# First feed-forward as 39 gathered tiles with added rows, beside the threshold search

### What is the reference?

```python
def _layernorm(x, axis=-1, eps=1e-05):
    m = jnp.mean(x, axis=axis, keepdims=True)
    v = jnp.var(x, axis=axis, keepdims=True)
    return (x - m) / jnp.sqrt(v + eps)

def _L0_ffn_ref(x, gate_weight, W1, b1, W2, b2, Ws1, bs1, Ws2, bs2):
    B, SEQ, D, E, F = (4, 128, 128, 8, 512)
    CAPACITY = 2
    Bb, s, Dd = x.shape                                  # 4, 512, 128
    Ee = gate_weight.shape[0]                            # 8
    xf = x.reshape(-1, Dd)
    S = xf.shape[0]                                      # 2048
    logits = xf @ gate_weight.T
    scores = jax.nn.softmax(logits, axis=-1).T
    k = S * CAPACITY                                     # 4096 of 16384 (expert, token) scores
    vals, idx = jax.lax.top_k(scores.reshape(-1), k)
    eidx = idx // S
    tidx = idx % S
    gate = jnp.zeros((Ee, S), x.dtype).at[eidx, tidx].add(vals)
    h = jax.nn.gelu(jnp.einsum('sd,edf->esf', xf, W1) + b1[:, None, :], approximate=True)
    y = jnp.einsum('esf,efd->esd', h, W2) + b2[:, None, :]
    out = jnp.einsum('es,esd->sd', gate, y)
    shared = jax.nn.gelu(xf @ Ws1 + bs1, approximate=True) @ Ws2 + bs2
    out = out + shared
    return out.reshape(Bb, s, Dd)

# reference(): six residual steps, each on _layernorm(x)
    x = x + _L0_attn_ref(...)     # 16 heads of 8, rotary, softmax over 512 keys
    x = x + _L0_xattn_ref(...)    # 16 heads, 77 context rows, masked
    x = x + _L0_ffn_ref(...)      # the feed-forward above
    x = x + _L1_attn_ref(...)     # 16 heads of queries, one key and value head
    x = x + _L1_xattn_ref(...)    # 8 heads of 64, keys and values from the context
    x = x + _L1_ffn_ref(...)      # 8 experts, the 2 best of each token, and a shared MLP
```

### What does the change do?

FFN0 becomes sparse in the manner of FFN1, by the same steps (`gathered`, `rup`, `rdown`), which get the phase as an argument. Its dense experts go; the shared MLP stays. After the search, `choose` and four steps `placea` to `placed` count the chosen tokens of each expert, and 13 `list` steps of three tiles each find the token of every slot. Rows of `tokens0` carry the 8 gates of the token behind its 128 features; ScalarE scales each result by its gate, and GpSimd adds it into one of three DRAM arrays (`sums`) by an indirect DMA with an add; tile i waits for the store of tile i - 3. The arrays are cleared at the start of the kernel. After the last tile, `sum` loads the three arrays back and adds them to x, batch by batch; SELF1's first norm, projections and lead stand behind it. GpSimd's splitting of expert weights moves out of FFN0: both layers' weights are split and stored in `halves` during SELF0, CROSS0 and SELF1. `yk` and `yv` stand in the rounds of the search, with one step of the shared MLP each.

```diff
 TILES = (TOPK + E * (P - 1)) // P
 LAG = 3
-NW, NG, NY, NR, NX = 3, 16, 8, 4, 4
+NW, NG, NY, NR, NX = 3, 14, 8, 4, 4
+CHUNK = 3
+CHUNKS = TILES // CHUNK
...
 
...
-        units = ([(e, tb) for e in range(E - 1) for tb in range(B)]
-                 + [(e, tb) for tb in range(B) for e in (E - 1, E)])
...
-        put("logits", FFN1, h=1)
...
+        put("soft", ph)
+        side = [(("gT", ph, 0), 1)]
         for tb in range(B):
-            side += [(("bias", FFN1, tb), 1)] + ([(("gT", FFN1, tb + 1), 1)] if tb + 1 < B else [])
+            side += [(("bias", ph, tb), 1)] + ([(("gT", ph, tb + 1), 1)] if tb + 1 < B else [])
+        lists = []
+        if ph == FFN0:
+            context = cross1_context()
+            for k in BITS:
+                put("bit", k)
+                put("bsum", k, h=1)
+                for x, h in context[:1]:
+                    put(*x, h=h)
+                context = context[1:]
+                put("passed", k)
+                for x in shared[:1]:
+                    put(*x)
+                shared = shared[1:]
+            put("choose", h=1)
+            for x in ("a", "b", "c", "d"):
+                put("place" + x, h=1)
+            lists = [("list", c) for c in range(CHUNKS)]
+            for x in lists[:AHEAD // CHUNK]:
+                put(*x, h=1)
+            lists = lists[AHEAD // CHUNK:]
+        else:
+            put("top2")
+            put("rank", h=1)
+            put("inverse", h=1)
+            for x in shared[:2 * FT]:
+                put(*x)
+            shared = shared[2 * FT:]
         extra = [(x, 0) for x in shared]
-        put("gathered", 0, h=1)
+        put("gathered", ph, 0, h=1)
         for i in range(TILES + LAG):
             if i % 2 == 0 and i + 2 < TILES:
-                put("gathered", i // 2 + 1, h=1)
+                put("gathered", ph, i // 2 + 1, h=1)
...
+                put(*lists[0], h=1)
+                lists = lists[1:]
             if i < TILES:
-                put("rup", i)
+                put("rup", ph, i)
             if i >= LAG:
-                put("rdown", i - LAG)
-            if i % 4 == 3 and side:
+                put("rdown", ph, i - LAG)
+            if (i % 4 == 3 if ph == FFN1 else i % 2) and side:
                 put(*side[0][0], h=side[0][1])
                 side = side[1:]
...
-    left = ffn(FFN0, cross0_tail, self_head(SELF1) + self1_lead)
-    run(merge(self1, left, 4))
+    ffn(FFN0, cross0_tail)
+    put("sum", 0)
+    run(norm(SELF1, 0))
+    later = [x for b in range(1, B) for x in [(("sum", b), 0)] + norm(SELF1, b)]
+    run(merge(self_head(SELF1) + self1_lead, later, 2))
+    run(self1)
     run(merge(cross1_steps, self1_tail, 4))
-    ffn_sparse(cross1_tail)
+    ffn(FFN1, cross1_tail)
+    for b in range(B):
+        put("final", b)
     return steps
 
...
+        tokens0 = nc.dram_tensor("tokens0", (NT * P, ROW0), F32).ap()
         tokens1 = nc.dram_tensor("tokens1", (NT * P, D), F32).ap()
-        halves = nc.dram_tensor("halves", (E, 2, P, 2, F), F16).ap()
+        halves = nc.dram_tensor("halves", (2, E, 2, P, 2, F), F16).ap()
+        sums = [nc.dram_tensor(f"sums{k}", (NT * P + P, D), F32).ap() for k in range(NSUM)]
         routed = nc.dram_tensor("routed", (3 * NT * P + TILES * P, D), F32).ap()
 
...
+        gathered = on_words[:, 4 * S:4 * S + NG * ROW0].rearrange("p (n d) -> p n d", n=NG)
         xgh = ch[:].rearrange("p a s -> p (a s)").rearrange("p (n s) -> p n s", n=NX)
         xgl = cl[:].rearrange("p a s -> p (a s)").rearrange("p (n s) -> p n s", n=NX)
         ry = rope[:].rearrange("p a s -> p (a s)").rearrange("p (n d) -> p n d", n=NY)
 
         back = [part.rearrange("p (k t d) -> p k t d", k=2, t=QT) for part in
...
+            def load_back0(b):
+                for k in range(NSUM):
+                    sp.dma_start(back0[b][:, k], sums[k][b * S:(b + 1) * S].rearrange("(t p) d -> p t d", p=P))\
+                        .then_inc(sem(f"back0_loaded{b}{k}"), 16)
 
             load_pack(1)
-            load_expert(0)
+            for k in range(NSUM):
+                zero_row = a["zq"][0, 0:2 * D].bitcast(F32).partition_broadcast(NT * P + P)
+                sp.dma_start(sums[k], zero_row).then_inc(sem("sums_cleared"), 16)
...
-                    b = args[1]
+                if kind == "xT" and args[0] in (FFN0, FFN1):
+                    ph, b = args
+                    rows = tokens1 if ph == FFN1 else tokens0[:, 0:D]
                     sp.wait_ge(sem("xn_ready"), done(*key))
-                    sp.dma_start(tokens(tokens1.rearrange("(b s) d -> b s d", b=B), b), xn[:, nth[key] % 2])\
...
+                if key == ("choose",):
+                    sp.wait_ge(sem("gates_listed"), 1)
+                    sp.dma_start(tokens0[:, D:ROW0].rearrange("(t p) e -> p t e", p=P), gate_rows[:])\
+                        .then_inc(sem("gates_stored"), 16)
+                if key in (("placed",), ("inverse",)):
+                    ph = FFN0 if key == ("placed",) else FFN1
+                    if ph == FFN0:
+                        sp.wait_ge(sem("st_filled"), at["sc", CROSS0, B * G - 1, 0, J - 1]["st"] + 1)
+                    sp.wait_ge(sem("halves_stored"), 16 * 4 * E * (LAYER[ph] + 1))
+                    sp.wait_ge(sem("experts_known"), LAYER[ph] + 1)
                     for i in range(NW):
-                        load_routed(i)
-                if kind == "rup" and args[0] + NW < TILES:
-                    sp.wait_ge(sem("st_filled"), routed_up(args[0]))
-                    load_routed_first(args[0] + NW)
...
+                if key == ("sum", 0):
+                    for i in range(TILES - NY, TILES):
+                        row_stored(sp, FFN0, i)
+                    for b in range(B):
+                        load_back0(b)
                 if key == ("mT", SELF0, 2):
...
+            PREPARE_AT = {("mT", SELF0, 6): (0, 1), ("mT", SELF0, 10): (2, 3), ("mT", SELF0, 13): (4,), ("mT", CROSS0, 2): (5,),
+                          ("mT", CROSS0, 6): (6,), ("mT", CROSS0, 10): (7,), ("mT", CROSS0, 13): (8,),
+                          ("mT", SELF1, 1): (9,), ("mT", SELF1, 2): (10, 11), ("mT", SELF1, 6): (12,),
+                          ("mT", SELF1, 10): (13, 14), ("mT", SELF1, 12): (15,), ("mT", SELF1, 14): (16, 17)}
+
+            def prepare(n):
+                ly, e = divmod(n, E + 1)
+                to = 1 - ly if e else ly
+                if n:
+                    pool.wait_ge(sem("halves_low"), 2 * n)
+                if e != 1 and n:
+
+                    pool.wait_ge(sem("halves_stored"), 16 * 4 * (ly * E + max(e - 1, 0)))
+                if ly and not e:
+
+                    pool.wait_ge(sem("mx_filled"), routed_down(FFN0, TILES - 1))
                 if not e:
                     for half in (0, 32):
-                        eng.dma_start(w1f[half:half + E, :], a["b1r"]).then_inc(sem("b1_loaded"), 16)
-                    pool.wait_ge(sem("b1_loaded"), 32)
+                        eng.dma_start(w1f[half:half + E, :], a["b1r"][ly]).then_inc(sem("b1_loaded"), 16)
+                    pool.wait_ge(sem("b1_loaded"), 32 * (ly + 1))
+                    pool.wait_ge(sem("rstd_ready"), finished["ln"])
+                    pool.wait_ge(sem("cl_ready"), finished["proj"])
                     high = w2f[:].bitcast(F16)[:, 0:F]
                     eng.tensor_copy(b1r[0:E, :], w1f[0:E, :]).then_inc(sem("bias_split"), 1)
                     eng.tensor_copy(high[32:32 + E, :], w1f[32:32 + E, :]).then_inc(sem("bias_split"), 1)
-                    pool.wait_ge(sem("bias_split"), 2)
+                    pool.wait_ge(sem("bias_split"), 3 * ly + 2)
                     eng.tensor_tensor(b1r[32:32 + E, :], w1f[32:32 + E, :], high[32:32 + E, :], ALU.subtract)\
                        .then_inc(sem("bias_split"), 1)
-                    pool.wait_ge(sem("bias_split"), 3)
-                eng.dma_start(w1f[:], a["w1"][1, e + 1]).then_inc(sem("expert_loaded"), 16)
-                eng.dma_start(w2f[:], a["w2"][1, e + 1]).then_inc(sem("expert_loaded"), 16)
-                pool.wait_ge(sem("expert_loaded"), 32 * (e + 1))
-                eng.tensor_copy(w1h[:, 0, :], w1f[:]).then_inc(sem("halves_high"), 1)
-                eng.tensor_copy(w2h[:, 0, :], w2f[:]).then_inc(sem("halves_high"), 1)
-                pool.wait_ge(sem("halves_high"), 2 * e + 1)
-                eng.tensor_tensor(w1l[:, 0, :], w1f[:], w1h[:, 0, :], ALU.subtract).then_inc(sem("halves_low"), 1)
-                pool.wait_ge(sem("halves_high"), 2 * e + 2)
-                eng.tensor_tensor(w2l[:, 0, :], w2f[:], w2h[:, 0, :], ALU.subtract).then_inc(sem("halves_low"), 1)
-                pool.wait_ge(sem("halves_low"), 2 * e + 2)
-                for second, low, half in ((0, 0, w1h), (0, 1, w1l), (1, 0, w2h), (1, 1, w2l)):
-                    eng.dma_start(halves[e, second, :, low], half[:, 0, :]).then_inc(sem("halves_stored"), 16)
-
...
+            def gather(ph, i):
```

(161 more changed lines are left out.)

392 lines of the change are left out of this document (217 added, 175 removed).

### What does the profiler show before the change?

How to read it: one execution, slowest core, us unless ns; L and a number is a source line. 1 busy time by engine, 2 the same in 40 slices (tenths; PEclk the granted TensorE clock), 3 DMA queues, 4 the chain that set the end, 5 groups by cost and what they waited for, 6 DMA issues and landing times.

```text
span 1173.8 us, 23962 instructions
## 1 busy us (share of the span) xinstructions
PE 982.1 (84%) x8098; PEld 520.0 (44%) x8098; DVE 784.8 (67%) x1869; ACT 703.1 (60%) x1277; POOL 348.4 (30%) x375
## 2 busy tenths in 40 slices
PE   3989888898899778899997889898888999739872
PEld 1122222223455356677763322222224777529871
DVE  3777789873445567777676778778846565585544
ACT  1366676767666657578873478677774443615551
POOL 5100302030100535356643261205240000017772
PEclk8586799979999979899998789899999999859997
DMA  7030102001110000001101022112110000017875
GB/s 226 1 96 9 55 11 72 20 1 33 50 32 15 19 10 19 11 28 28 28 12 46 14 87 68 37 51 86 51 55 1 1 10 19 10 64 227 275 240 181
DMA packets 50441, 67.47 MB, mean 57 GB/s; under 512 B 6646, under 2 KB 33559, under 8 KB 50132
## 3 DMA queue, kind: packets, MB, share of 16 engines
q1 hardware_dynamic: 44948, 52.40, 14.7%
q0 software_dynamic: 5376, 13.54, 3.6%
HBM read 49.20 MB, written 17.24 MB: 57 GB/s over the span
## 4 chain that ended last, share of the span: by engine, by line
PE 54%; DVE 14%; issue 5%; ACT 4%; DMA 3%; POOL 2%; SPq 1%; POOLq 0%; DVEq 0%; ACTq 0%
PE pv L1408 8%; PE mx L1354 5%; PE small L1282 4%; PE small L1284 4%; PE small L1283 4%; DVE mneg L1709 4%; PE mx L1282 3%; PE mx L1284 3%; PE mx L1283 3%; PE small L1384 3%; PE small L1415 1%; DVE xn L1667 1%; PE small L1443 1%; PE mx L1503 1%; PE pv L1405 1%
## 5 line engine op out<-in xcount | busy, mean ns | idle before, releaser
L1164 ACT ACTIVATE pt<-small 128x512 f32<-128x512 f32 (+1 forms) x608 | 330.2, 598 | 182.7 <-PE small L1384 111.2
L1709 DVE TENSOR_REDUCE mneg<-mx 128x1 f16<-128x512 f32 x512 | 322.9, 685 | 84.6 <-PE mx L1354 82.9
L1354 PE MATMUL mx<-ks,qs 32*128 32x512 f16 x512 | 136.9, 423 | 49.4 <-DVE mneg L1709 31.3
L1408 PE MATMUL pv<-pt,va 128*32 128x512 f32 x1024 | 156.0, 685 | 3.0 <-ACT pt L1164 2.8
L1214 ACT ACTIVATE pt<-small,b 128x512 f32<-128x512 f32 x160 | 109.8, 688 | 75.1 <-PE small L1284 67.7
L1354 PEld LDWEIGHTS mx<-ks,qs 32*128 32x128 f16 x512 | 32.0, 92 | 232.8 <-issue 210.7
L1384 PE MATMUL small<-qm,ks 32*128 32x512 f16 x512 | 128.4, 413 | 7.2 <-ACT pt L1164 7.1
L992 POOL TENSOR_TENSOR rstd<-veps,minus_half 128x4 f32<-128x4 f32 x24 | 24.7, 1030 | 365.1 <-DVE veps L1656 365.1
L779 POOL TENSOR_TENSOR cross<-pt,cross 128x512 f16<-128x512 f32 x54 | 63.8, 1184 | 74.1 <-ACT cross L1087 43.9
L1282 PE MATMUL mx<-w2h,cross 128*128 128x128 f16 x432 | 80.6, 223 | 2.7 <-DVE mneg L1709 1.7
L1006 POOL TENSOR_TENSOR cl<-cf,ch 128x512 f16<-128x512 f32 (+1 forms) x21 | 23.9, 1140 | 198.2 <-ACT ch L1087 198.2
(11 more groups left out here) (303 smaller groups left out, 2307.4 us busy)
## 6 DMA issues: line engine op xcount, KB each, us to landing
ks<-halves SPq DMA_DIRECT2D x26, 256.0 KB
qs<-halves SPq DMA_DIRECT2D x26, 256.0 KB
qs<-planes SPq DMA_DIRECT2D x48, 128.0 KB, 2.2
planes<-ch SPq DMA_DIRECT2D x40, 128.0 KB, 2.4
w1f<-halves SPq DMA_DIRECT2D x13, 256.0 KB
w2f<-halves SPq DMA_DIRECT2D x13, 256.0 KB
w1f<-in_w SPq DMA_DIRECT2D x10, 256.0 KB, 2.6
w2f<-in_w SPq DMA_DIRECT2D x10, 256.0 KB, 2.6
```

Of the source, the lines that this page charges most:

```text
L1164: eng.activation(pt[0:rows, t % NPT, :], small[0:rows, score_bank[u], :], ACT.Exp, scale=scale)\
L1354: mm(mx[:, u % NMX, :], qs[r, slot_of[ph, n], tile(qt)], ks[r, ks_slot[ph, n], :], start=True, stop=True)\
L1408: last = mm(out, vals, pt[:, t, :], start=kt == 0, stop=kt == QT - 1)
L1709: eng.tensor_reduce(mneg[:, n % 2, qt, r:r + 1], mx[:, u % NMX, :], AX.X, ALU.max, negate=True)\
```

### What were the times without the change?

| | |
|---|---|
| median of 3 runs | 1180.07 us (1170.36 to 1183.91) |
| profiled execution, its own time | 1175.63 us |
| its span in the trace | 1173.8 us |
| TensorE matmul busy | 982.1 us (84%) |
| VectorE busy | 784.8 us (67%) |
| ScalarE busy | 703.1 us (60%) |
| GpSimd busy | 348.4 us (30%) |
| mean granted TensorE clock | 0.907 |
| bytes moved by DMA | 67.47 MB |

### What was predicted before the run?

TensorE bounds the dense first feed-forward, but only the stretch behind the search shrinks: its serial replacement totals 157 us, a draw; the lead gains 10, splitting wins 2, clearing and competing splitting lose 4. Forecast 1172 us, range 1142 to 1210.

### What happened to the run time?

The edit cost 10.5% of the run time.

The kernel became slower: 1301.22 us (median of 4 runs, 1294.32 to 1302.63) against 1175.21 us before (1168.91 to 1183.91), a ratio of 1.1055 with a 95% interval of 1.0961 to 1.1148. The prediction was 1172 us, range 1142 to 1210.

The account below looks back on a forecast made before the run.

Parts of the forecast that it names:

- the clears: Kernel start: clearing three arrays delays the first loads, and weight splitting competes in the first two attentions; estimated 4 us lost.
- the tiles: First feed-forward: 39 tiles, estimated 88 us against 92 us in the last phase, with less for TensorE, more for VectorE.
- its own handshake: Threshold search: bound by VectorE and TensorE exchanging; with shared steps and context projections as filling still ends near 470 us.
- The strongest rival: Tiles: adding stores land at 9 us, not 4.9; phase 29 us more, kernel about 1201 us; slower by over 1%: 0.31.
- Choosing, placing and the first lists: Behind the search: about 120 VectorE instructions at 0.22 us and some eight exchanges with TensorE, estimated 33 us.
- From the last tile to the start of the sum: After the tiles: the last store, the load back and the start of the sum, 13 us.
- the first query stack: Before the second self-attention: sum, norm, projection and query stack, estimated 23 us.
- The lead: Second self-attention's start: alone on VectorE, with three more norms and sums, 32 us instead of 42, a gain of 10.
- Weight splitting in the first two attentions: GpSimd's splitting leaves the first feed-forward, an estimated 2 us won, but competes in the first two attentions.

### Why was the prediction wrong?

**Main cause: the clears.** Just ahead of the kernel's first stores three DRAM arrays are filled with zeros, each by a copy that reads one and the same 512-byte row 2176 times. The prediction put this clearing, together with GpSimd's weight splitting, at 4 us. The kernel's first row maximum came 88.6 us later (114.4 us against 25.8 us). The clears alone, put into the kernel before, cost 82.9 us (1261.4 us, one run, against 1178.5 us); with zero rows of their own as the source, at the same place and in the same 512-byte pieces, the changed kernel took 1219.0 us in place of 1301.2 us. The step that failed is that term of the sum: it had no row behind it, though the copies stand in the queue just ahead of the stores that SELF0's first maxima need. At 36 GB/s the 3.3 MB took about 90 us, and issuing the first two stores behind them took 37.32 us, against 1.23 us before; with separate source rows the queue moved 270 GB/s in that place. Why one row read by all is slow is not shown by these runs, nor whether the row itself or the step of zero that repeats it counts; that it is the repeated row, and not the size of the pieces or their number, is.

This term is not the whole miss. With own zero rows the kernel was still 3.1% slower than before and outside the forecast range, which ended at 1210 us. Most of that are the tiles, 25 us over their estimate, and the search, 11 us longer than before.

**The search was not held up by its own handshake alone.** The prediction took it that the shared MLP's steps and the context's key and value projections fill the 15 rounds of the threshold search for nothing and that the search ends as before. From the last transposed norm it took 71.5 us against 60.3 us. The projections stand in each round between VectorE's counts and its reading of the sums, so they lengthened the round: in the kernel with own zero rows 65.4 us from the first count to the end of the last with them, 46.3 us with the projections moved between the tiles, at a kernel time of 1198.2 against 1219.0 us.

**The tiles were under-sized.** The prediction gave the 39 tiles 88 us, from the 92 us of the last phase, whose stores do not add, and less work for TensorE. They took 113.0 us. The strongest rival named adding stores, and the price it gave (29 us more) is close to the 25 us measured, but by luck: it had them land later, at 9 us against 4.9 us, while they landed 4.0 us after their issue in the median (in the kernel whose clears read 128 zero rows, 17 times each). What grew is their time on GpSimd, 1.59 against 0.99 us each, 23 us over 39 stores, and their time on the DMA engines. With plain stores in that kernel the stretch of the stores fell from 114.2 to 94.3 us and the kernel from 1230.3 to 1211.5 us. With plain stores and a GpSimd step of 0.59 us ahead of each, so with the DMA traffic of plain stores, the stretch went back to 109.3 us with less busy DMA engines (0.68 against 0.79). In all three GpSimd went from one instruction to the next, mostly with only 0.2 to 0.3 us between them, and started a store every 3.19, 2.61 and 3.04 us in the median. So GpSimd's time for a gather and a store sets the pace of the tiles. The whole time rose only from 1211.5 to 1215.3 us with the step, while in the two traces the rest behind the stores was 13.6 us shorter at a higher granted clock (0.88 against 0.85); what the pace is worth in the whole time is not settled. The Trainium skill, page "DMA: Bandwidth & Descriptors", section "SWDGE vs HWDGE vs iDMA", says that a DMA issued from GpSimd has its descriptors computed by software there, and that adding during a DMA goes only that way; the trace agrees in so far as GpSimd is occupied for the issue, and longer for the adding form.

**Right steps.** Choosing, placing and the first lists took 28 us from the search's end to the first tile (estimate 33). From the last tile to the start of the sum, at 732.3 us, were 14 us (estimate 13), then 22 us to the first query stack (estimate 23). The lead (SELF1's first query stacks and row maxima) took 31.4 us without dense steps beside it (estimate 32) in place of 42.4 us, a gain of 11 us where 10 were forecast.

**Weight splitting in the first two attentions** was put in the same 4 us term: from the first maximum to the last norm ahead of the search the kernel took 391.3 us against 383.9 us. The granted clock was 0.89 in both and TensorE was busy for 339.0 against 338.2 us, so the clock is not the reason. In that stretch GpSimd was busy for 111 us against about 57 us, but no run took the splitting out, so that these 7.5 us are its price was only argued.

**The second half**, from SELF1's first products on, had no term in the sum and took 7.2 us more. Nearly all of it lies in SELF1 (before, then after: length; busy us and instructions of TensorE, its weight loads, VectorE, ScalarE, GpSimd; granted clock; DMA share; GB/s):

```profile
669.00:881.00 212.00, 186.53 (x1216) 52.98 (x1212) 160.35 (x305) 156.40 (x300) 69.27 (x97) 0.93 0.19 61
786.00:1005.00 219.00, 193.78 (x1222) 54.66 (x1224) 160.59 (x305) 157.55 (x302) 71.36 (x100) 0.89 0.20 63
```

For the same products TensorE was busy 7.3 us longer, at a granted clock of 0.89 in place of 0.93. Why the clock was lower no run shows.

### What carries over to other kernels?

Work that is off the path of the data can still stand in the path of the queue: before a bulk copy goes ahead of the first stores of a kernel, take its rate from a row of the same form, and let a fill read as many source rows as it writes. In a list that each engine walks in order, a filling step belongs where no engine reads the awaited value behind it; here the same twelve steps lengthened the search by 19 us and the tiles by nothing. When a dense phase becomes a gathered one, price it by the engine that issues the gathers and stores, not by the matrix products that go. And judge a small edit by the stretch that it touches, with the granted clock beside it: the first two attentions, with the same code, took 389.5 us in one trace and 400.5 us in another, at 0.89 and 0.85.

### What was unexpected of the hardware?

Three copies, each of 2176 rows of 512 bytes from one and the same DRAM row, moved 36 GB/s with 22.6% of the 16 DMA engines' time; from separate rows, and with the first stores beside them, the queue moved 270 GB/s with 90.5%. While the slow copies were pending, issuing the next ones took tens of microseconds: 41.74 us for the three clears, 37.32 us for the two stores behind them, against 1.23 us for the same stores before. The adding indirect store of 128 rows took 1.59 us of GpSimd and went out as one packet for each 512-byte row (4864 packets of that size in the stretch of the stores, which is 38 times 128, and none with plain stores), yet it landed after 4.0 us in the median, the plain ones of the kernel before after 4.9 us.
